# Gathered rows for the second dense group of a graph convolution, and norms by pieces

### What is the reference?

```python
def conv(h, W, b):
    m = jnp.concatenate([h[dst], h[src], edge_attr], axis=1) @ W + b
    return jax.ops.segment_sum(m, dst, num_segments=n_nodes)
h = jax.nn.relu(conv(x, W1, b1))
h = jax.nn.relu(conv(h, W2, b2))
return conv(h, W3, b3)
...
x = _layernorm(x + _L0_gnn_ref(...))
# two PNA layers, each: min, max, mean, std, sum over the edges of a node, two linear maps, and
out = (out - mu) / jnp.sqrt(var + EPS_BN) * g + b
return jax.nn.relu(out)
...
x = _layernorm(x + _L1_gnn_ref(...))
```

### Which lines change?

In the first convolution only the first dense group of each turn is multiplied; the other three groups (two gathered ones and the second dense group) have their rows fetched by indirect DMA. Both dense groups are still counted and stored. The products of the first dense group run between the counting products of the second one of the same turn, and the pass has no trailing group. The third gather of a turn waits for the first group's product of that turn. The source weights are held as a block-diagonal 128 x 128 matrix, so that the norms transpose and multiply two blocks of nodes in one instruction. The first norm loads the shared weights beside its rows and multiplies each of five pieces when it is normed; the last batch norm and the last layer norm become one program.

```diff
-    LAG = 1 if first else 0
+    gathered = list(range(1, TURN)) if first else POS_P
+    multiplied = [0] if first else list(range(NQ))
+    added_at = {q: (POS_P[-1] if first else POS_E[q] + 1) for q in multiplied}
+    NR, NZ = len(gathered), len(multiplied)
...
-                for p, pos in enumerate(POS_P):
+                for p, pos in enumerate(gathered):
                     pool.wait_ge(s_idx[p], k + 1)
                     pool.wait_ge(s_part, k * H + (nth[pos] + 1))
                     gate(pool)
+                    if first and p == NR - 1:
+                        pool.wait_ge(s_part, k * H + (H + 1))
+                        gate(pool)
                     for j in range(GC):
                         pool.indirect_dma_start(
...
-            def dense(k, q, count=True, between={}):
+            def dense(k, q, between):
+                multiply = not first or q - 1 in multiplied
                 for i in range(GC):
...
-                    for hi in range(i * BLOCKS // GC, (i + 1) * BLOCKS // GC):
+                    for hi in range(i * BLOCKS // GC, (i + 1) * BLOCKS // GC if multiply else 0):
...
-                        mm = pe.matmul(p_z[:, 0:PARTS], adj[:, (q + LAG) % 2, hi, :], hs[:, hi, :],
+                        mm = pe.matmul(p_z[:, 0:PARTS], adj[:, (q - 1 if first else q) % 2, hi, :], hs[:, hi, :],
                                        start=(hi == 0), stop=(hi == BLOCKS - 1))
...
-            if first:
-                dense(KT, 0, count=False)
-                scatter(KT, 0, KT * H + 1)
...
-        self.source = sb("w_source", [D, D])
+        self.source = sb("w_source", [P, P])
...
+        nc.scalar.copy(w.source[0:D, 0:D], p_t[:, 1, :])
+        nc.scalar.copy(w.source[D:, D:], p_t[:, 1, :])
...
+def first_norm(chip, a, a_rows, b_rows, out_rows, w, q_rows, shared):
...
+            for tile, rows in shared:
+                sp.dma_start(tile, rows).then_inc(s_shared, 16)
...
+            def turn(c):
+                i = c % 2
+                pe.wait_ge(norm.s_norm, c // CHUNKS + 1)
...
+                for h in range(2):
+                    two = b[:, c * B + 2 * h:c * B + 2 * h + 2, :].rearrange("p b f -> p (b f)")
+                    t = pe.transpose(p_x[:, i, h * P:(h + 1) * P], two, chip.ident[:, :])
...
+            def multiply(c):
...
+                for h in range(2):
+                    t = pe.matmul(p_q[:, i, h * P:(h + 1) * P], x_t[:, i, h * P:(h + 1) * P], w.source[:, :],
+                                  start=True, stop=True)
...
-def batch_norm(chip, w, out_rows=None, out_chip=None, next_w=None, q_rows=None):
+def batch_norm(chip, w, out_rows, next_w, q_rows):
...
-                for b in range(B):
-                    t = pe.transpose(p_x[:, i, b * D:(b + 1) * D], xt[:, i, b * P:(b + 1) * P],
-                                     chip.ident[0:D, 0:D])
+                for j in range(2):
+                    t = pe.transpose(p_x[:, i, j * P:(j + 1) * P], xt[:, i, j * P:(j + 1) * P], chip.ident[:, :])
...
+def last_norm(chip, w, b_rows, out_rows):
...
+            for c in range(NCH):
+                n, of = divmod(c, CHUNKS)
...
+                v.tensor_tensor(four_blocks(x[:, at, :]), of_halves(p_x[:, c % 2, 0:B * D]), four_blocks(b[:, at, :]),
+                                ALU.add).then_inc(s_rows, 1)
...
-            residual_norm(chip, h, x_pad, x1, ws[0], q_rows, a_rows=h3)
+            first_norm(chip, h, h3, x_pad, x1, ws[0], q_rows, shared_loads(chip, ws, kept))
...
-            batch_norm(chip, ws[0], out_rows=x2, next_w=ws[1], q_rows=q_rows)
+            batch_norm(chip, ws[0], x2, ws[1], q_rows)
...
-            batch_norm(chip, ws[1], out_chip=x3)
-            residual_norm(chip, x3, x1, out)
+            last_norm(chip, ws[1], x1, out)
```

More of the change, by code:

```diff
@@ L803, in far_turns @@
                 for q in range(NQ)])
-        done_with = lambda pos: [q for q, p in enumerate(POS_E) if p + 1 == pos]
-        dense_before = lambda pos: sum(p + 1 < pos for p in POS_E)
+        done_with = lambda pos: [q for q in multiplied if added_at[q] == pos]
+        dense_added_by = lambda pos: sum(added_at[q] <= pos for q in multiplied)
+        copies_before = lambda pos: sum(p < pos for p in POS_E if p not in gathered)
         @block.sync
@@ L991, in by_window @@
                 if first:
-                    pe.wait_ge(s_by_place, k * NQ + (sum(p < pos for p in POS_E) + 1))
-                pe.wait_ge(s_by_sum, k * len(POS_P) + (sum(p < pos for p in POS_P) + 1))
+                    pe.wait_ge(s_by_place, k + (copies_before(pos) + 1))
+                pe.wait_ge(s_by_sum, k * NR + (sum(p < pos for p in gathered) + 1))
                 gate(pe)
                 products(pos, slot).then_inc(s_part, 1)
-            def dense(k, q, count=True, between={}):
+            def dense(k, q, between):
+                multiply = not first or q - 1 in multiplied
                 for i in range(GC):
                     m = q * GC + i
-                    if count and first:
+                    if first:
                         pe.wait_ge(s_pair, k * EM + (m + 1))
@@ L1014, in dense @@
                         mm.then_inc(s_count, 1)
-                    if i == 0 and first:
+                    if i == 0 and first and multiply:
                         pe.wait_ge(s_adj, k * EM + (q * GC + 2))
@@ L1093, in _ @@
                             between[3] = lambda pos=pos: turn(k, pos)
[L1094 to L1097 removed]
+                        dense(k, POS_E.index(pos), between)
             pe.wait_ge(s_added, KT * H + 1)
[L1099 removed]
+            pe.wait_ge(s_dense_added, KT * NZ + 1)
             gate(pe)
@@ L1183, in _ @@
                           .then_inc(s_idx[p], 1)
-                        if pos == POS_P[-1]:
-                            nodes(k)
-                    elif first:
+                    if pos == POS_P[-1]:
+                        nodes(k)
+                    if first and pos in POS_E:
                         q = POS_E.index(pos)
-                        copy_places(k, pos)
+                        if pos not in gathered:
+                            copy_places(k, pos)
                         evacuate(k, q)
@@ L1570, in residual_norm @@
         view = lambda t, n: by_partition(t)[:, n * W:(n + 1) * W, :]
-        piece = lambda t, n: t[:, n * W:(n + 1) * W, :]
+        piece = norm.piece
         @block.sync
@@ L1591, in _ @@
+            for i in (0, 1):
+                sp.wait_ge(s_q_out[i], final_count(i))
             sp.wait_ge(s_out, 16 * PIECES)
+            sp.wait_ge(s_shared, 16 * len(shared))
         @block.gpsimd
         def _(pool):
[L1595 to L1603, removed]
@@ L1604, in _ @@
-            if w:
-                pool.wait_ge(s_norm, PIECES)
-                pipeline(pool, (0, load))
+            for n in range(PIECES):
+                norm.scale(pool, n)
         @block.tensor
         def _(pe):
[L1610 to L1615, removed]
+            def turn(c):
+                i = c % 2
+                pe.wait_ge(norm.s_norm, c // CHUNKS + 1)
+                if c >= 2:
+                    pe.wait_ge(s_xt, c - 1)
+                for h in range(2):
+                    two = b[:, c * B + 2 * h:c * B + 2 * h + 2, :].rearrange("p b f -> p (b f)")
+                    t = pe.transpose(p_x[:, i, h * P:(h + 1) * P], two, chip.ident[:, :])
@@ L1630, in _, with copy_x, to_rows @@
+            pe.wait_ge(s_shared, 16 * len(shared))
+            for c in range(NCH + 1):
+                if c < NCH:
+                    turn(c)
+                if c:
+                    multiply(c - 1)
         @block.scalar
         def _(act):
+            def copy_x(c):
+                act.wait_ge(s_turn, c + 1)
+                if c >= 2:
+                    act.wait_ge(s_q, c - 1)
+                nc.scalar.copy(x_t[:, c % 2, :], p_x[:, c % 2, 0:PAIR]).then_inc(s_xt, 1)
+            def to_rows(c):
+                act.wait_ge(s_q, c + 1)
+                if c >= 2:
+                    act.wait_ge(s_q_out[c % 2], 16 * (c // 2))
+                nc.scalar.copy(q_stage[:, c % 2, :, :], p_q[:, c % 2, 0:B * D].rearrange("p (b f) -> p b f", b=B))\
+                  .then_inc(s_stage, 1)
@@ new lines, in _ @@
+            for n in range(PIECES + 2):
+                if n < PIECES:
+                    norm.square(nc, act, n)
+                if 0 <= n - 1 < PIECES:
+                    norm.deviation(nc, act, n - 1)
+                if 0 <= n - 2:
+                    for c in range((n - 2) * CHUNKS, (n - 1) * CHUNKS):
+                        copy_x(c)
+                        if c:
+                            to_rows(c - 1)
+            to_rows(NCH - 1)
+        @block.vector
+        def _(v):
+            norm.begin(v)
@@ L1632, in _ @@
             for n in range(PIECES + 1):
                 if n < PIECES:
-                    act.wait_ge(s_center, n + 1)
-                    if n >= 2:
-                        act.wait_ge(s_var, n - 1)
```

(93 more changed lines are left out.)

377 lines of the change are left out of this document (172 added, 205 removed).

### Where does the old version spend its time?

One profiled execution on the slowest core, in us unless ns is written; L12 is line 12 of the kernel. 1 busy time (PEld: TensorE's weight loads), 2 busy tenths in 40 slices (PEclk: granted clock), 3 DMA queues, 4 the chain that ended last, 5 costly groups with the idle time before them and its releaser, 6 DMA issues. The chain is left out here.

```text
span 12853.8 us, 172495 instructions
## 1 busy us (share of the span) xinstructions
PE 8300.7 (65%) x54244; PEld 6465.8 (50%) x54245; DVE 4585.1 (36%) x6264; ACT 2246.4 (17%) x3485; POOL 5680.2 (44%) x5901
## 2 busy tenths in 40 slices
PE   4777777677776777764566555656655655566565
PEld 3555555566665656554444444444544444444443
DVE  5555555211112111123333333333333333333334
ACT  3444444100000000011111111111211111111112
POOL 3444444344444444435444444444244444444442
PEclk9888888777777777767777777777777777777776
DMA  4433334555555555541111111111111111111111
GB/s 132 147 138 137 137 141 143 182 179 177 178 178 181 177 177 177 176 128 37 44 39 43 42 42 42 42 45 40 48 46 45 41 44 41 44 42 43 42 43 49
DMA packets 417558, 1230.75 MB, mean 96 GB/s; under 512 B 122422, under 2 KB 221597, under 8 KB 368847
## 3 DMA queue, kind: packets, MB, share of 16 engines
q1 hardware_dynamic: 217096, 748.78, 16.7%
q0 software_dynamic: 187232, 233.06, 9.3%
q10 hardware_dynamic: 13160, 248.05, 4.8%
HBM read 948.01 MB, written 281.42 MB: 96 GB/s over the span
## 5 line engine op out<-in xcount | busy, mean ns | idle before, releaser
L1831 POOL DMA_INDIRECT data<-q_rows,idx x3328 | 3150.5, 947 | 3777.7 <-ACT idx L1958 2634.7
L901 POOL DMA_INDIRECT data<-h_parts,idx x2508 | 2480.7, 989 | 3108.9 <-PE p_part L916 1181.4
L1025 PE MATMUL p_z<-hs,adj 128*128 128x192 bf16 x22442 | 2707.3, 278 | 813.8 <-issue 806.5
L1025 PEld LDWEIGHTS p_z<-hs,adj 128*128 128x128 bf16 x22442 | 2223.0, 111 | 1393.8 <-issue 1188.5
L2033 DVE TENSOR_TENSOR_SCAN run<-reset,run,p_turn 128x1024 f32<-128x1024 bf16 x416 | 976.3, 2347 | 2780.5 <-remote 2272.5
L1851 PE MATMUL p_back<-ident,run 128*128 128x128 f32 x3344 | 612.4, 344 | 1372.9 <-DVE run L2033 1314.6
L1851 PEld LDWEIGHTS p_back<-ident,run 128*128 128x128 f32 x3344 | 514.8, 181 | 1756.2 <-issue 1756.0
L1862 PE MATMUL part<-hot,back 128*128 128x128 f32 x6688 | 1005.8, 304 | 505.7 <-issue 258.2
L1963 ACT COPY back<-p_back 128x1024 f32<-128x1024 f32 x418 | 423.2, 1012 | 5198.6 <-PE p_back L1851 3344.7
L1857 PE MATMUL part<-hot,t 128*128 128x128 f32 x6688 | 1062.5, 326 | 268.5 <-issue 268.5
L1862 PEld LDWEIGHTS part<-hot,back 128*128 128x128 f32 x6688 | 920.5, 216 | 521.7 <-issue 520.3
(11 more groups left out here) (305 smaller groups left out, 6573.4 us busy)
## 6 DMA issues: line engine op xcount, KB each, us to landing
adj<-counted SPq DMA_DIRECT2D x304, 1568.0 KB
counted<-adj ACTq DMA_DIRECT2D x76, 3136.0 KB
reset<-flags SPq DMA_DIRECT2D x208, 512.0 KB
data<-q_rows,idx POOLq DMA_INDIRECT x3328
data<-h_parts,idx POOLq DMA_INDIRECT x2508
feat<-in_ea_blocks SPq DMA_DIRECT2D x208, 128.0 KB
ea<-in_ea_cols SPq DMA_DIRECT2D x154, 88.0 KB
rden<-node_rows SPq DMA_DIRECT2D x50, 256.0 KB
```

The costliest lines, as they stand in the source:

```text
L901: pool.indirect_dma_start(out=data[:, p, j, 0:PARTS], out_offset=None, in_=table[:, :], in_offset=bass.IndirectOffsetOnAxis(ap=idx[:, p, j ...
L1025: mm = pe.matmul(p_z[:, 0:PARTS], adj[:, (q + LAG) % 2, hi, :], hs[:, hi, :], start=(hi == 0), stop=(hi == BLOCKS - 1))
L1831: pool.indirect_dma_start(out=data[:, r, j, :], out_offset=None, in_=q_rows[:, :], in_offset=bass.IndirectOffsetOnAxis(ap=idx[:, r, j:j + ...
```

### How long did it take before?

| | |
|---|---|
| time, median of 3 runs (lowest to highest) | 12860.52 us (12851.51 to 12861.55) |
| the profiled execution, time and span | 12855.59 us, 12853.8 us |
| TensorE busy (granted clock, mean of the span) | 8300.7 us, 65% (0.753) |
| VectorE busy | 4585.1 us, 36% |
| ScalarE busy | 2246.4 us, 17% |
| GpSimd busy | 5680.2 us, 44% |
| first convolution, counting of groups | 114 to 2289 us |
| first norm, from its first weight load | 5640 to 5770 us |
| last batch norm and last layer norm | 12764 to 12854 us |

### What did the forecast say?

No engine was full in the first convolution, its loop paced by ScalarE's copy and TensorE in turn. Savings of 185 + 12 + 100 = 297 us gave 12560 us, 8 in 10 between 12430 and 12690.

### Faster or slower?

Slower: a run takes 2.1% more time than it did.

The kernel became slower.

| | before | after |
|---|---|---|
| time, median (lowest to highest) | 12858.32 us (12808.37 to 12929.21) | 13135.25 us (13066.89 to 13215.44) |
| ratio, 95% interval | | 1.0212 (1.0181 to 1.0242), +277 us |
| profiled execution: time, span | 12855.59 us, 12853.8 us | 13211.78 us, 13210.0 us |
| TensorE busy, granted clock over the span | 8300.7 us, 0.753 | 8056.2 us, 0.728 |
| GpSimd busy | 5680.2 us | 6084.5 us |

The account below looks back on a forecast made before the run.

Parts of the forecast that it names:

- 45 us in a turn of some 52, without being the limit: First convolution: three gather groups, the extra one costing GpSimd 15 us, make 45 us a turn without limiting it.
- DMA stalls stay, since the counted tables are still stored: First convolution: waits put down to DMA would remain because the counted tables are still stored; no size given.
- 5 us a turn from the products taken away: First convolution: one group's 98 products leave TensorE, saving about half of 9.6 us copy waits a turn, 185 us in all.
- The 12 us for the trailing group: After the first convolution's loop: about 12 us saved on the trailing group.
- The norms: Three norms: first about 55 us less, second 25, last 20, together 100 us.
- The strongest way to the other side: First convolution: third gather and its DMA traffic lengthen each turn 6 us, 230 us more, ending at 12990; slower: chance 0.04.
- The clock: Rival from the experiments, first convolution: TensorE's lower granted clock, 0.68 for 0.85, makes turns long; no chance given.

### Why was the prediction wrong?

The forecast was 12560 us, 2.3% faster; measured were 13135.25 us, 2.1% slower (ratio 1.0212, 1.0181 to 1.0242).

The main cause: gathers issued from GpSimd hold back TensorE's 98 products of `adj` and `hs` where the two run beside each other for more than some microseconds, and the change brought a third group of gathers. The time that ScalarE's copies start late beside gathers rose from 442 to 871 us. After the change GpSimd issues 22 gathers in a row, some 28 us, over the one counting group that has the products between its columns. That group took 38.3 us in a turn instead of 18.9, and a turn 68.4 us instead of 57.2. With the third gather left out, and the work of TensorE unchanged, a turn took 52.8 us and the kernel 12543 us where before took 12801 on that chip. With as many bytes brought by plain DMAs from the sync queue, of consecutive rows, the turn took 54.6 us, and with all gathers kept and their bytes cut to a third it stayed at 68.4 us, both on a chip that is 1 to 2% slower in other stages. With all 98 products moved behind the group's counting, that group was back at 16.3 us, but the products crawled instead, one in 0.71 us while gathers were issued and for some 2.4 us behind the last, and the turn was still 64.6 us.

Point by point:

- **The step that failed** is that three groups of gathers are "45 us in a turn of some 52, without being the limit". GpSimd's own time was priced rightly: 33 issues of 1.06 us in the mean with 0.30 us between them are 45 us. What it does to another engine was not priced at all. An engine that is off the path was taken to cost nothing; its issuing slowed the products from one in 0.08 to 0.16 us to one in 0.71 us. The third gather cost some 15.6 us a turn (68.4 - 52.8), 591 us in 38 turns; by the ratios of the two kernels to before, 549 us.
- **"DMA stalls stay, since the counted tables are still stored"** put the stalls that stood in the trace before down to the store. They look like the new ones: 442 us in which a copy started over 1.5 us late, all of them beside gathers. This sum was to be had from the trace before. In the change, with the first store moved behind the second group's copies a turn was only 2.4 us shorter.
- **5 us a turn from the products taken away** was nearly right where it could be seen: with the third gather left out, which leaves as many gathers as before, a turn was 4.4 us shorter than in the profile before, and 3.6 us shorter than the same first convolution on the same chip (56.3 us). In the change itself the group that lost its products fell from 19.5 to 16.2 us and the gaps between groups by 5.0 us in sum; the other group's 19.4 us more ate it. The 12 us for the trailing group were about 11: from the last copy to the start of that pass's last addition 5.0 us instead of 15.9.
- **The norms** were right in sum: 100 us forecast, 92 in the traces (68 in the first, for 55; 10 in the second, for 25; 14.5 at the end, for 20), and 111 us (87 to 159) when the norms were changed alone. Each part was off by 5 to 15 us, and that these errors nearly cancelled is luck.
- **The strongest way to the other side** had the right suspect, the third gather, and the wrong size: 6 us more a turn, where it was 11.1. It was thought of as GpSimd's time and DMA traffic, and not as a brake on TensorE, and it got too small a chance (slower: 0.04).

The clock was a rival: its granted share in this stage, a mean of stretches at 1.2 and at 2.4 GHz, fell from 0.85 to 0.68. It costs little beside the rest: with the third gather left out it was 0.75, a counting product took 488 ns instead of 506 and one of the 98 products 270 instead of 281, which over 44 and 98 of them in a turn is 0.8 and 1.1 us of the 15.6.

The Trainium skill, "DMA: Bandwidth & Descriptors", section "SWDGE vs HWDGE vs iDMA", says that for a DMA issued from GpSimd software on its cores computes the descriptors, and that for one from the sync queue hardware does. The two kinds differ here as well: as many bytes cost some 15.6 us a turn from GpSimd and 1.8 from the sync queue (54.6 - 52.8, the first on the slower chip). The Trainium skill, "SBUF — State Buffer", section "Who interferes with whom", says that a DMA never contends with a compute engine. For the bytes this case agrees, since a third of them took the same 68.4 us; but the rule must not be read as saying that a gather cannot slow TensorE.

What stays open is the way by which a gather from GpSimd reaches TensorE. With the products in one block, 44 in the mean pass at full pace while gathers are already under way, and only then they crawl; the counting columns of a group without products are hardly held (9 us late in 412 copies). That looks like a store of ready work that runs out and is refilled too slowly, but no run showed what it is. The crawl isn't tied to the gathers' packets: 166 of 520 steps from one product to the next in the crawl had none of them in flight. But it outlives the last issue by some 2.4 us, so it isn't tied to GpSimd's busy time alone either. A reload of the program through the DMA queues is not seen: the page of the profile counts 71 packets of the instruction queues in the whole execution of 13210 us, and the trace has 7 of them in the first convolution. No run brought scattered rows without GpSimd, so that part of a gather is not told apart from its issuing. Nor was it tried whether gathers held back until the products are through would keep the gain.

### What carries over to other kernels?

An engine with idle time left is not always free to take more work: before giving GpSimd more gathers, look in the trace before at what the other engines do while its gathers are being issued, and whether events come late just then. Where a row fetch has to run beside a dense stream of short products on TensorE, count its price in TensorE's time, and bring what can be brought by plain DMAs from another queue (here 54.6 us a turn instead of 68.4). When idle time is put down to a transfer that ended long ago, as here to a load of weights that ran at 36 to 40 us, the name is wrong, and the moment itself has to be searched for what else was going on.

### What did the runs show of the hardware that had not been expected?

- Gathers issued from GpSimd slow short products on TensorE, which share no semaphore and no data with them: one in 0.71 us instead of one in 0.083 us, after the first 36 to 57 products of a block, and until 2.2 to 2.8 us behind the last gather's end.
- The cost hardly depends on the gather's bytes: 128 rows of 384 B or of 128 B, 68.4 us a turn either way (in profiles of different sessions), and 0.94 us for most issues in both (1.06 in the mean).
- Under such a gather the record of a counting product can end 8 us before the copy that waits for it starts, and the sum of these late starts, 871 us, is 429 us above that of before, where the stage grew by 423. A recorded end of a product is therefore no proof that its result was there; the start of the engine behind it is the safer sign.
- Two chips differ by 3.6% on the same kernel: before took 12801.32 us on one and 13257.66 us on another; of two kernels that differ by one transfer the one with more to do had the lower ratio, by 0.0098, when it ran on the other chip.
